# Token tiles turned on TensorE, half of the weight sums taken during the attention, softmax sums spread over 128 rows

**Profiler page.** How to read it: one execution, slowest core, us unless ns; L and a number is a source line. 1 busy time by engine, 2 the same in 40 slices (tenths; PEclk the granted TensorE clock), 3 DMA queues, 4 the chain that set the end, 5 groups by cost and what they waited for, 6 DMA issues and landing times.

```text
span 2423.5 us, 32488 instructions; the slowest of 8 cores (2386.6 to 2423.5 us)
## 1 busy us (share of the span) xinstructions
PE 1934.1 (80%) x9602; PEld 916.4 (38%) x9602; DVE 1552.6 (64%) x2533; ACT 893.6 (37%) x1031; POOL 578.9 (24%) x467
## 2 busy tenths in 40 slices
PE   0377778837788888787888888847999999999997
PEld 0134334413344444343444343413444444444443
DVE  0266656727888888888888888705655565466544
ACT  0122322413356665465656555641222222222221
POOL 0300000034044444444343434440000000000000
PEclk9779888968989999898989999978999999999998
DMA  9599999853023232323232321231222222322211
GB/s 182 142 218 234 251 213 256 242 131 95 14 73 93 77 97 77 81 63 97 77 94 68 97 75 57 75 77 43 60 57 62 44 60 54 62 57 57 42 37 44
DMA packets 231271, 238.35 MB, mean 98 GB/s; under 512 B 176480, under 2 KB 192992, under 8 KB 220864
## 3 DMA queue, kind: packets, MB, share of 16 engines
q1 hardware_dynamic: 202880, 114.49, 22.4%
q10 hardware_dynamic: 15104, 63.05, 8.7%
q0 software_dynamic: 13120, 58.72, 8.4%
HBM read 177.11 MB, written 33.82 MB: 87 GB/s over the span
## 4 chain that ended last, share of the span: by engine, by line
PE 57%; DVEq 10%; issue 9%; DVE 9%; DMA 8%; ACT 2%; POOLq 2%; ACTq 1%; POOL 1%; SPq 1%
PE lp L1170 10%; PE acc L1123 10%; PE sp L1100 9%; PE dp L1184 9%; PE mp L1080 9%; DMA kt<-kst 6%; PE pj L1043 4%; PE cp L1155 2%; DVE mc L834 2%; DVEq L777 2%; DVEq L893 2%; ACT st L683 1%; DVE tri L846 1%; PE sp L1105 1%; DVEq L864 1%
## 5 line engine op out<-in xcount | busy, mean ns | idle before, releaser
L834 DVE TENSOR_REDUCE mc<-mp 128x1 f32<-128x512 f32 (+1 forms) x1152 | 696.2, 654 | 166.5 <-PE mp L1084 98.9
L694 ACT ACTIVATE pt<-sp 128x1024 bf16<-128x1024 f32 (+3 forms) x640 | 571.3, 895 | 469.0 <-PE sp L1105 200.0
L1080 PE MATMUL mp<-kT,qT 128*128 128x512 bf16 (+1 forms) x1152 | 382.2, 382 | 82.5 <-DVE mc L834 45.8
L1123 PE MATMUL acc<-pt,vP 128*128 128x512 bf16 (+3 forms) x1280 | 355.8, 361 | 61.2 <-ACT st L683 52.8
L1100 PE MATMUL sp<-qT,kT 128*128 128x512 bf16 (+3 forms) x1280 | 373.0, 364 | 4.5 <-DVE qT L827 4.4
L1170 PE MATMUL lp<-wgS,xqT 128*128 128x512 fp8e4 x1024 | 245.8, 383 | 36.6 <-DVE hbuf L936 30.6
L711 ACT ACTIVATE sgb<-lp,sgu 128x512 f32<-128x512 f32 x128 | 87.8, 687 | 480.5 <-PE lp L1170 480.5
L936 DVE SCALAR_TENSOR_TENSOR hbuf<-lp,sgu,sgb 128x512 f32<-128x512 f32 x128 | 95.6, 749 | 251.8 <-PE lp L1170 242.2
L1170 PE MATMUL lp<-wuS,xqT 128*128 128x512 fp8e4 x1024 | 244.6, 382 | 0.0
L1184 PE MATMUL dp<-wdS,hqT 128*128 128x512 fp8e4 x1024 | 226.0, 382 | 4.8 <-DVE outb L925 4.8
L1080 PEld LDWEIGHTS mp<-kT,qT 128*128 128x128 bf16 x1152 | 113.1, 101 | 223.9 <-issue 152.3
(11 more groups left out here) (106 smaller groups left out, 1997.1 us busy)
## 6 DMA issues: line engine op xcount, KB each, us to landing
wt<-wgt ACTq DMA_DIRECT2D x16, 1024.0 KB, 9.0
xin<-xp SPq DMA_DIRECT2D x32, 512.0 KB, 8.6
wt<-wut ACTq DMA_DIRECT2D x16, 1024.0 KB, 10.0
wt<-wdt ACTq DMA_DIRECT2D x16, 1024.0 KB, 7.5
wt<-wgt POOLq DMA_DIRECT2D x16, 1024.0 KB, 5.2
wt<-wut POOLq DMA_DIRECT2D x16, 1024.0 KB, 5.2
wt<-wdt POOLq DMA_DIRECT2D x16, 1024.0 KB, 5.4
v<-vst ACTq DMA_DIRECT2D x32, 260.0 KB, 2.6
```

Source lines behind the costliest of these rows:

```text
L694: e.activation(bass.AP(pt, (n % 3) * 1024 + o, [[3072, 128], [512, 2], [1, 512 - o]]), bass.AP(sp, (n % 2) * 1024 + o, [[2048, 128], [512, ...
L834: e.reduce_max(mc[:, j * 8 + c:j * 8 + c + 1], mp[n % 3][:, 0:w], axis=AX).then_inc(v_m, 1)
L1080: x = e.matmul(mp[n % 3][:, 0:w], q[:, i * 128:(i + 1) * 128], k[:, c * 512:c * 512 + w], start=True, stop=not last)
L1123: x = e.matmul(acc[:, o:512], vP[h // 2 % 2][:, vo:vo + 128], pt[:, po + o:po + 512], start=(m == 0 and a == 0), stop=(m == 4 * s_ + 3 and ...
```

**Timings so far.**

| what | before |
|---|---|
| median of 3 runs | 2418.57 us (2417.41 to 2450.27) |
| the profiled execution, its own time | 2425.09 us |
| its span (the slowest core; cores from 2386.6) | 2423.5 us |
| busy PE / DVE / ACT / POOL | 80% / 64% / 37% / 24% |
| DMA | 238.35 MB, mean 98 GB/s |
| mean granted clock of TensorE, by core | 0.923 to 0.933 |

**Computes.**

```python
# x: (4, 4096, 1024); heads H = 16 of D = 64; INNER = 4096
def attn(x):                                   # causal, rotary q and k
    q, k, v = split(x @ wqkv)
    q, k = rope(q, pos), rope(k, pos)
    probs = softmax(q @ k.T / sqrt(64) + causal)
    return (probs @ v) @ wo
def wquant(w):                                 # ternary weights
    scale = 1 / clip(mean(abs(w)), 1e-5)
    return clip(round(w * scale), -1, 1) / scale
def aquant(x):                                 # a scale for each token
    scale = 127 / clip(max(abs(x), -1), 1e-5)
    return clip(round(x * scale), -128, 127) / scale
def ffn(x):
    h = silu(aquant(x) @ wquant(w_gate).T) * (aquant(x) @ wquant(w_up).T)
    return aquant(h) @ wquant(w_down).T
x = x + layernorm(attn(layernorm(x)))
x = x + layernorm(ffn(layernorm(x)))
```

**Change tried.** Eight 128x128 transposes on TensorE and a copy by ScalarE replace the DMA transpose of a token tile; their two PSUM buffers are taken from the projection's, which go from four to three. The staging buffers of the rotations go from two to four. ScalarE sums 24 of the 48 weight pieces in the projection, and the other 24, in 96 quarters, between the groups of heads 0 to 4; the scales of the two later matrices are computed in two steps. The total over partitions goes through DRAM in place of a matmul. A head's 2048 softmax sums are stored and loaded again as 128 rows of 16 ahead of their reciprocals. The maxima are dealt to the groups by the cost of each group's matmuls. GpSimd waits on semaphores where it drained at the start, issues two of three weight loads later, and works in pieces of 512 columns.

```diff
+COST = [0.0]
+for r_ in range(NG):
+    s_, m_ = group(r_)[1:]
+    COST.append(COST[-1] + (4.0 if m_ < 4 * s_ else 4.5 - (m_ - 4 * s_)))
 def maxima_at(n):
...
-    return min(NM * (h + 1) + NM * r // NG, NM * H)
+        a, b, r0, k = NM * (h + 1), NM * (h + 2), 0, NG
+    done = (COST[r] - COST[r0]) / (COST[r0 + k] - COST[r0])
+    return min(a + int((b - a) * done), NM * H)
...
+        def load_sums(h):                               # SyncE
+            p = h % 2
+            e.wait_ge(d_l[p], 64 * (h // 2 + 1))
...
+            e.dma_start(lg[:, p * 16:(p + 1) * 16],
+                        bass.AP(ls_h, h * NT, [[16, 128], [1, 16]])
+                        ).then_inc(d_lg[p], 16)
...
-        for w, w_s, done in ((wk_h, wkS, d_wk), (wq_h, wqS, d_wq),    # GpSimd
-                             (wv_h, wvS, d_wv)):
...
-        e.memset(bass.AP(vst, 64, [[2080, 128], [65, 32], [1, 1]]), 1.0)
-        e.drain().then_inc(g_one, 1)
+        load_wx(wk_h, wkS, d_wk)
+        def rstd(n, mv, o, rs, done):
             e.tensor_scalar(rs[:, o + 1:o + 2], mv[:, o + 1:o + 2], EPS, None,
-                            ALU.add)
-            e.drain()
+                            ALU.add).then_inc(g_ve, 1)
+            e.wait_ge(g_ve, n + 1)
...
         for t in range(4):
             e.wait_ge(v_mv, t + 1)
-            rstd(mva, (t % 2) * 2, rsa, g_rs)
+            rstd(t, mva, (t % 2) * 2, rsa, g_rs)
+        load_wx(wq_h, wqS, d_wq)
+        load_wx(wv_h, wvS, d_wv)
...
-            e.tensor_tensor(cn[:], st[h % 2][0:64, :], rb[:],
-                            ALU.mult).then_inc(g_cn, 1)
+            for i in range(0, NT, 512):
+                x = e.tensor_tensor(cn[:, i:i + 512], st[h % 2][0:64, i:i + 512],
+                                    rb[:, i:i + 512], ALU.mult)
+            x.then_inc(g_cn, 1)
...
+        def turned(t):                                  # ScalarE
+            c, j = divmod(t, 4)
+            e.wait_ge(t_tp, t + 1)
...
+            e.activation(
+                bass.AP(xnT, (c % 2) * 4096 + j * 128,
+                        [[8192, 128], [512, 8], [1, 128]]),
+                bass.AP(tp[t % 2], 0, [[1024, 128], [128, 8], [1, 128]]),
+                AF.Copy).then_inc(s_xt, 1)
...
-            for n in range(6 * c, 6 * c + 6):
-                weight_sum(n)
+            for j in range(3):
+                weight_sum(3 * c + j)
+                if c + 1 < NCH:
+                    turned(4 * c + 4 + j)
...
+        def piece_sum(x):
+            if x > 0:
+                e.wait_ge(s_wb, x)
+            if x + 1 < NWB:
+                load_wb(x + 1)
+            e.wait_ge(d_wb[x % 2], 16 * (x // 2 + 1))
+            w = wb[:, x % 2 * 512:x % 2 * 512 + 512]
+            e.activation(w, w, AF.Abs, accum_out=wsum[:, NWA + x:NWA + x + 1]
+                         ).then_inc(s_wb, 1)
...
+            if n % 2 == 1 and n // 2 < NWB:             # after a group's exponentials
+                piece_sum(n // 2)
...
         def normalise(t):                               # VectorE
-                e.wait_ge(d_xt[(c - 1) % 2], 64 * ((c - 1) // 2 + 1))
+            if t >= 4:
+                e.wait_ge(t_tp, t - 3)
...
         def rotate(c, r):
-            if n >= 2:
-                e.wait_ge(d_ks[p], 16 * (n // 2))
+            if n >= 4:
+                e.wait_ge(d_ks[p], 16 * (n // 4))
...
-            e.reciprocal(rg[r0:r0 + 4, :], lg[r0:r0 + 4, :]).then_inc(v_rl, 1)
+            e.reciprocal(rg[:, p * 16:(p + 1) * 16],
+                         lg[:, p * 16:(p + 1) * 16]).then_inc(v_rl, 1)
...
+        def turn(t):                                    # TensorE
+            e.wait_ge(v_xn, t + 1)
+            if t >= 2:
+                e.wait_ge(s_xt, t - 1)
+            for k in range(8):
+                o = (t % 4) * 1024 + k * 128
+                i = e.transpose(tp[t % 2][:, k * 128:(k + 1) * 128],
+                                xn[:, o:o + 128], idn[:])
+            i.then_inc(t_tp, 1)
...
+            for g in range(3):                          # the order in a chunk
+                keys(g)
+            turn_next(0)
+            keys(3)
...
+            queries(0)
+            turn_next(1)
+            queries(1)
+            queries(2)
+            turn_next(2)
+            queries(3)
...
+            values(0)
+            turn_next(3)
+            for j in range(1, 4):
+                values(j)
```

More of the change, by code:

```diff
@@ L26 @@
 NWT = 48
+NWA = 24
+NWB = 4 * (NWT - NWA)
 M_ORDER = []
@@ L97, in build_nc @@
     esP = ExitStack()
-    pj = esP.enter_context(nc.psum_tensor("pj", [128, 4096], F32))
+    pj = esP.enter_context(nc.psum_tensor("pj", [128, 3072], F32))
+    tp = [esP.enter_context(nc.psum_tensor("tp%d" % i, [128, 1024], BF16))
+          for i in range(2)]
     esP.close()
@@ L209, in sem @@
         return es.enter_context(nc.semaphore(name))
+    d_frac = sem("d_frac")
     d_pos = sem("d_pos")
-    d_cst = sem("d_cst")
+    d_idn = sem("d_idn")
+    d_msk = sem("d_msk")
     d_wk = sem("d_wk")
@@ L217, in build_nc @@
     d_x = [sem("d_x%d" % i) for i in range(4)]
-    d_xt = [sem("d_xt0"), sem("d_xt1")]
     d_tab = sem("d_tab")
-    d_ks = [sem("d_ks0"), sem("d_ks1")]
+    d_ks = [sem("d_ks%d" % i) for i in range(4)]
     d_vs = [sem("d_vs0"), sem("d_vs1")]
@@ L226, in build_nc @@
     d_l = [sem("d_l0"), sem("d_l1")]
+    d_lg = [sem("d_lg0"), sem("d_lg1")]
+    d_wb = [sem("d_wb0"), sem("d_wb1")]
+    d_wp = sem("d_wp")
+    d_wa = sem("d_wa")
     d_rl = sem("d_rl")
@@ L236, in build_nc @@
     g_cst = sem("g_cst")
-    g_one = sem("g_one")
+    g_ve = sem("g_ve")
+    g_an = sem("g_an")
     g_rs = sem("g_rs")
@@ L248, in build_nc @@
     s_ws = sem("s_ws")
+    s_wb = sem("s_wb")
+    s_xt = sem("s_xt")
     s_ve = sem("s_ve")
@@ L353, in program_sync @@
                     t = 4 * (c + 1) + r // 2
-                    turn(t)
                     if t + 4 < NKB:
                         load_x(t + 4)
-        e.wait_ge(d_ks[0], 16 * 4 * NCH)
-        e.wait_ge(d_ks[1], 16 * 4 * NCH)
+        for p in range(4):
+            e.wait_ge(d_ks[p], 16 * 2 * NCH)
         e.wait_ge(d_vs[0], 16 * 2 * NCH)
@@ L420, in program_sync @@
                 spread(h - 1)
+            if h == 5:
+                scale_sums(1)
             sums(h, 1)
@@ L507, in program_gpsimd @@
             e.tensor_scalar(a, pos[:], inv[:, 0:1], i * PI / 2, ALU.mult,
-                            ALU.add)
-            e.drain()
+                            ALU.add).then_inc(g_an, 1)
+            e.wait_ge(g_an, 6 * i + 1)
             e.tensor_scalar(trn[:], a, 0.15915494309189535, MAGIC, ALU.mult,
[L511 to L520, removed]
+                            ALU.add).then_inc(g_an, 1)
+            e.wait_ge(g_an, 6 * i + 2)
+            e.tensor_scalar(tq[:], trn[:], -MAGIC, -C1, ALU.add,
+                            ALU.mult).then_inc(g_an, 1)
+            e.wait_ge(g_an, 6 * i + 3)
+            e.tensor_tensor(a, a, tq[:], ALU.add).then_inc(g_an, 1)
+            e.wait_ge(g_an, 6 * i + 4)
+            e.tensor_scalar(tq[:], trn[:], -MAGIC, -C2, ALU.add,
+                            ALU.mult).then_inc(g_an, 1)
+            e.wait_ge(g_an, 6 * i + 5)
+            e.tensor_tensor(a, a, tq[:], ALU.add).then_inc(g_an, 1)
+            e.wait_ge(g_an, 6 * i + 6)
             e.tensor_scalar(a, a, PI, -PI, ALU.min,
                             ALU.max).then_inc(g_red, 1)
-            e.drain()
         for t in range(4, NKB):
             e.wait_ge(v_mv, t + 1)
-            rstd(mva, (t % 2) * 2, rsa, g_rs)
+            rstd(t, mva, (t % 2) * 2, rsa, g_rs)
         e.wait_ge(t_v, NKB)
@@ L531, in program_gpsimd @@
         e.wait_ge(v_rot, 8 * NCH)
-        e.wait_ge(d_ks[0], 16 * 4 * NCH)
-        e.wait_ge(d_ks[1], 16 * 4 * NCH)
+        for p in range(4):
+            e.wait_ge(d_ks[p], 16 * 2 * NCH)
         e.wait_ge(d_vs[0], 16 * 2 * NCH)
         e.wait_ge(d_vs[1], 16 * 2 * NCH)
-        e.wait_ge(s_ws, NWT)
+        e.wait_ge(s_ws, NWA)
         for b in range(3):
@@ L556, in ternary @@
             src, wi, o = weight_src(n)
-            w = wt[:, (n % 2) * 2048:(n % 2 + 1) * 2048]
             e.wait_ge(d_wu[n % 2], 16 * (n // 2 + 1))
-            e.tensor_scalar(w, w, wsc[:, wi:wi + 1], MAGIC, ALU.mult, ALU.add)
+            w = [wt[:, i:i + 512] for i in range((n % 2) * 2048,
+                                                 (n % 2) * 2048 + 2048, 512)]
+            for i in range(4):
+                e.tensor_scalar(w[i], w[i], wsc[:, wi:wi + 1], MAGIC,
+                                ALU.mult, ALU.add)
             e.drain()
-            e.tensor_scalar(w, w, MAGIC + 1.0, MAGIC - 1.0, ALU.min, ALU.max)
+            for i in range(4):
+                e.tensor_scalar(w[i], w[i], MAGIC + 1.0, MAGIC - 1.0, ALU.min,
+                                ALU.max)
             e.drain()
-            e.tensor_scalar(w, w, -MAGIC, 1.0, ALU.add, ALU.mult)
+            for i in range(4):
```

(129 more changed lines are left out.)

110 lines of the change are left out of this document (60 added, 50 removed).

**After the run.** Faster: a run takes 5.4% less time than it did.

The changed kernel takes 2283.84 us, the median of four runs (2281.40 to 2287.80), against 2417.99 us before: the ratio is 0.9464, with a 95% interval of 0.9423 to 0.9505. The profiled execution took 2287.8 us; its slowest core spans 2286.2 us, 137.3 less than before. Some executions of a kernel fall into a second, slower state of the chip; the medians of this document are of all executions, and leaving the slow ones out moves none of them by more than 1.1 us.

The account below looks back on a forecast made before the run. It took three stretches to matter: the start waiting for angle tables, VectorE's store waits in the projection, TensorE and VectorE holding each other up in the attention. 35 + 6 + 14 + 27 - 5 = 77 us, hence 2341 us, range 2285 to 2400.

Parts of the forecast that it names:

- The start: Before the first rotation: semaphores replace GpSimd's drain and one weight load stays ahead; rotation 35 us earlier, of 39.
- The projection: Projection loop: 6 us from less contention in the first chunk, plus 2 us a chunk, 14 in all.
- most of the stores' wait would come back behind TensorE: Projection: of VectorE's 10.9 us a chunk waiting for stores, most returns as values' matmuls follow the next chunk's transposes.
- fewer weight pieces in the queues would help: Projection loop: queues lose half the weight pieces, and the transposes; counted within 2 us a chunk, 14 in all.
- TensorE sees half, 27: Attention, sixteen heads: reciprocals of 16 columns free 53 us of VectorE; TensorE gains half, 27 us.
- The division cut in four: Attention: a division that occupied GpSimd for 4.5 us is cut in four; no separate gain given.
- The weight pieces in the attention: Attention: ScalarE gains 96 quarter pieces, some 60 us, into 303 us idle in 700; charged 5 us.
- The counter-case: Attention: ScalarE stops 3.5 us before each of 96 pieces; half reaching TensorE adds 168 us, about 2510; slower given 0.07.

**Why the prediction was right in its direction and short in its size.**

The forecast was 2341 us, 77 less than before; measured were 2283.84, 134 less, 1.2 us under the low end of its range. The main cause of the measured outcome is that VectorE is no longer held up in the attention, by long reciprocals and by GpSimd's division. With the reciprocals alone back at 512 columns the kernel took 2332.05 us, 48.2 more. With the division whole as well it took 2333.81, and with the reciprocals also back at their old place in VectorE's order 2400.09, another 66.3. In the trace of the kernel before, the seven heads of heads 1 to 14 in which the division held VectorE took 69.0 us on average and the other seven 61.0, some 56 us in all. Against these stand 35.6 us that the weight sums in the attention cost. With the old start put back the kernel lost 34.3 us.

- The start was foretold as 35 us, by a gap in the trace: a tile read at 19.48 us whose scale came at 58.66. The first rotation moved up 41.1 us, and with the drain and the three loads ahead of it put back alone the kernel took 2318.09 us. The reason was right: the drain lasted until the last of the loads had landed, 58.3 us.
- The projection was foretold as 20 us (6 in the first chunk, 14 in the others) and gave 25.7, of which 7.9 in the first chunk (from 55.4 to 47.5 us, between the first rotations of two chunks). That most of the stores' wait would come back behind TensorE was right: of 10.9 us a chunk 10.1 went, and VectorE's wait for the first keys rose from 20.4 us in five chunks to 67.6 in six. That fewer weight pieces in the queues would help was wrong: with all 48 pieces in the projection it took 359.8 us, and with 24 the same. Whether the stores' wait went by the two more staging buffers or by the transposes that left the queues was not tried apart.
- The step that failed is "TensorE sees half, 27", the sum for 53 us of VectorE time freed by short reciprocals. It was mis-sized: the kernel lost nearly all of it when the reciprocals alone were put back, 48.2 us for 16 x 3.1 = 50. With the long form TensorE waited 20.9 us in 400 for the maxima (seven reciprocals), and 0.7 with the short. VectorE was busy for 327.12 of 390 us in the late heads before, which left room on average, but TensorE can run only three maxima ahead, and every 3.3 us stop used that up.
- The division cut in four was named beside the reciprocals and had no price. The cut itself is worth nothing: whole again, the kernel took 2281.61 us. What counts is when it starts. GpSimd divides when VectorE's reciprocals have come through. With these after the 12th row maximum of a head, the division fell on VectorE's four-element operations (casts and subtractions of 128x4) in about every second head, and one of them then took up to 4.53 us in place of 0.18. With the reciprocals after the 24th maximum, the kernel with the whole division was held in one late head of ten. The change moves the reciprocals by these twelve maxima, in a line that the cut diff does not show, and the prediction put the move at nothing. The Trainium skill, "SBUF — State Buffer", section "Who interferes with whom", says that a VectorE cast, or an operation with two SBUF inputs, can be held for a whole GpSimd instruction by the port pair that they share, and that a reduction is not. The traces agree with it: the held casts and two-input operations ended within 0.1 us of the division, while the reductions of the maxima, most of which read PSUM and not SBUF, took at most 0.69 us before and after.
- The weight pieces in the attention were charged 5 us of 60 us of ScalarE time, and cost 35.6 us in all, since with all of them back in the projection the kernel took 2248.21 us. The counter-case had the right mechanism and the wrong size: 39.0 us of waits for 76 pieces is 0.5 us each, not 3.5, but a few are as long as 7.13 us, and TensorE stood still behind them for up to 6.81 us.
- The maxima dealt by cost had no term. Dealt evenly, the kernel took 2295.10 us, 11.3 more.

So the total fell short because two stalls of VectorE were priced too low: 27 us for some 104, the 48 of the reciprocals by their run and the 56 of the division by the heads of the kernel before. It was by luck not further off, since the loss of the weight pieces was priced too low as well, 5 us for 36. The parts do not add up exactly: in the attention 48 + 56 + 11 - 41 = 74 us stand against 67 measured.

**What to carry to other kernels.**

A stop of an engine costs what its partner's buffers cannot cover, whatever its average share says: here a 3.3 us stop behind a lead of three tiles was paid nearly in full. When two engines get in each other's way by a chance of timing, look at what triggers the one and what is due on the other at that moment; here a move by twelve maxima did what cutting the operation in four did not need to do. And when heads that do the same work differ in length, sort them before looking for an average cause: about every second late head before took 69 us and the others 61, and one operation told them apart. And before moving work out of a stage, show that the stage waits for it: the weight sums were free beside the projection, and cost the kernel 35.6 us in the attention.

**What the runs showed of the hardware that was not expected.**

A GpSimd drain behind loads that GpSimd issued lasted until the last of them had landed: GpSimd went on at 58.66 us after a landing at 58.3, and, with the old start put back into the changed kernel, at 51.34 after 51.0.

A VectorE cast of four elements can take 25 times its usual 0.18 us while GpSimd divides, and the whole head is then longer: 67.2 us and more where this happened in the late heads of the kernel before, 62.3 and less where it did not.

The clock granted to TensorE in the late heads was lower where these were long. The windows of before and after (us, then the busy time of PE, PEld, DVE, ACT and POOL with counts, the clock, DMA share, GB/s):

```profile
974.00:1364.00 390.00, 323.79 (x1781) 160.34 (x1779) 327.12 (x558) 224.12 (x265) 176.90 (x96) 0.94 0.30 80
```

```profile
910.00:1310.00 400.00, 353.68 (x2056) 180.43 (x2054) 351.07 (x649) 258.94 (x305) 257.43 (x391) 0.99 0.37 95
```

It was 0.99 in the changed kernel, 0.96 with the reciprocals alone back at 512 columns, 0.94 before, and 0.91 with the division whole and the reciprocals at their early place as well. But it was 0.97 with the division whole, and with all weight sums in the projection, where the late heads are as short as in the changed kernel. Summed over heads 5 to 14, TensorE was busy 54.4 us a head before and 51.0 after, for the same matmuls. So 3.4 of the 8.1 us that a late head gained show as faster matmuls and not as shorter waits. The runs do not separate the clock from the stops that went with it.
